# A depthwise 5x5 convolution behind a group norm: patches between swapped and wide blocks, the scale's products on GpSimd, some stores on ScalarE's queue

## The chip, the cores and the metric

The kernel runs on one core of one Trainium2 chip. The metric is the device time of one execution in microseconds. The kernel before takes 2172.21 us, the median of three runs (2171.37 to 2174.21).

## What is computed

The input x has 16 images of 256 channels of 128 x 128, float32. Each is normalised by groups of 8 channels (32 groups, eps 1e-5), convolved channel by channel with a 5 x 5 kernel that has 16 nonzero taps made from 8 weights (each appears once with a plus and once with a minus), and added to x:

```python
def _gn(v, G=32, eps=1e-5):
    g = v.reshape(B_, G, C_ // G, H_, W_)
    m = jnp.mean(g, axis=(2, 3, 4), keepdims=True)
    s = jnp.var(g, axis=(2, 3, 4), keepdims=True)
    return ((g - m) / jnp.sqrt(s + eps)).reshape(v.shape)

x = x + _L0_conv_ref(_gn(x), L0_conv_weight)   # depthwise, 5x5, padding 2
```

## The kernel before

**Tiles.** A step t handles one group of 8 channels (CG) of four images (QB); there are 32 groups times 4 sets of images, T = 128 steps. The step's input lies in one of five slots of `xt` (SBUF, 128 partitions: rows of the image in four blocks of 32). The result is added into the same slot and stored from there. A load or store moves one block of 32 rows of one image: four a (step, image), 16 loads and 16 stores a step, 128 KB each.

**Engines.** Each runs its own program, ordered by semaphores. `in_steps` (L146) writes the first and last steps out and puts those between into a hardware loop whose body holds a fixed number of steps (2 on TensorE and VectorE, 10 on ScalarE, 20 on GpSimd).

- SyncE (L168) stores step t (`store`, L175, which waits for the step's eight adds) and reloads the slot with step t + 5 (`reload`, L170): images 0, 1, 2 stored, 0 reloaded, 3 stored, 1, 2, 3 reloaded.
- ScalarE (L343), in `after_event(t)` (L388): `take_root(t + 1)` (three small activations, L375 to L378, from the totals in PSUM), `make_mean(t + 2)`, one `squares` of t + 2, four `normalize` of t + 1 (L385, into `u`), three more `squares`, four `sum_x` of t + 3 (L353). Each sum or square is an activation with an accumulator read behind it.
- VectorE (L464) per pair of channels p, four pairs a step (`quads`, L508): `from_crossed` of the pair before (two transpositions of "swapped" blocks from PSUM to `z`, L506), at p = 0 `scale_of(t + 1)` (reciprocal L468 and four small products, L470 to L478), `from_wide` (L497) of this pair, `to_patches` (L489) of the pair AHEAD = 3 further on: a transposition of 32 x 32 blocks of `u` into `patches`.
- TensorE (L206) per channel (`channel`, L233): six `to_wide` calls (480 columns each) and six `to_crossed` calls (128 columns each) as 64 x 64 tiles, two matmul records a call. The upper halves of a wide block are done one channel later, those of a crossed block two channels later. `wide` has four banks (one a channel), `crossed` two (one a pair). Ahead of an even channel it waits for its patches and for `wide_kept` (the bank of two pairs ago transposed); ahead of the crossed calls of an even channel for `z_made` (the swapped block of two pairs ago transposed, L261). In channel EVENT = 1 it sums the statistics over the partitions (`total`, L279 to L286): the lower rows between the wide and crossed calls, the upper rows at the channel's end (L273 to L276). They need `sum_x` of t + 3 and `squares` of t + 2, and ScalarE's next `take_root` and `make_mean` need them.
- GpSimd (L429): per channel one `add` of `z` into `xt` (L447), and in every fourth step one `band` product (L441) behind each add, the weights of the next channel group.

**Order around the change.** The swapped block of a step's last pair is transposed at the start of the next step's VectorE program, then come the scale's products. `from_wide` of pair n waits for adds up to 2n - 2, as `z` has four places. `normalize` waits for `shift_made`, the last product. The patches' ring has four pairs.

Of the kernel before, what the change touches and what calls it, by code (L numbers as in the profile page):

```python
# [11 lines left out]
P = 128  # L12
BLK = 32
# [27 lines left out]
AHEAD = 3  # L41

CROSSED = 4

# [4 lines left out]
def preact_conv(nc, x, taps, band_mask, out):  # L49
# [19 lines left out]
    with ExitStack() as ctx:  # L69
# [15 lines left out]
        eps = sb("eps", [P, 1])  # L85
        spare = sb("spare", [P, 1])
# [6 lines left out]
        shift = sb("shift", [P, QB])  # L93

# [11 lines left out]
        stored = [sem(f"stored{b}") for b in range(QB)]  # L106
        consts_in = sem("consts_in")
# [13 lines left out]
        ratio_made = sem("ratio_made")  # L121
        scale_made = sem("scale_made")
# [46 lines left out]
        def _(sp):  # L169
            def reload(t, b):  # L170
                if t + SLOTS < T:
                    sp.wait_ge(stored[b], (t + 1) * 16 * QR)
                    load(sp, t + SLOTS, b)
# [14 lines left out]
            for t in range(T - 1):  # L188
# [4 lines left out]
                store(t, 3)  # L193
# [8 lines left out]
            for b in range(QB):  # L202
                sp.wait_ge(stored[b], (T + 1) * 16 * QR)

        @block.tensor
        def _(pe):  # L206
# [26 lines left out]
            def channel(n, j, c, between=None):  # L233
# [21 lines left out]
                if between is not None:  # L255
# [19 lines left out]
                if between is not None:  # L275
                    between(upper)  # L276
# [11 lines left out]
            def quads(t, j):  # L288
# [12 lines left out]
                for c in range(CG):  # L301
# [12 lines left out]
                    channel(t * CG + c, j, c, statistics if c == EVENT and not last else None)  # L314
# [3 lines left out]
            for turn in range(TURNS):  # L318
# [7 lines left out]
                if turn == 2:  # L326
                    pe.wait_ge(ones_set, 2)
# [16 lines left out]
        def _(act):  # L344
# [26 lines left out]
            def take_root(t, j):  # L371
# [3 lines left out]
                nc.scalar.activation(var, totals[:, 0, :], ACT.Identity, bias=eps[:, :], scale=1.0 / N_ALL)\  # L375
# [5 lines left out]
            def normalize(t, j, b):  # L381
                act.wait_ge(shift_made, t + 1)
                if not isinstance(t, int) or t >= 2:
                    act.wait_ge(patches_made, (t - 1) * PAIRS)
                nc.scalar.activation(u_image(j % 2, b), image(j, b), ACT.Identity,  # L385
                                     scale=scale[:, b:b + 1], bias=shift[:, b:b + 1]).then_inc(u_made, 1)

            def after_event(t, j):  # L388
# [12 lines left out]
                if left >= 3:  # L401
                    for b in range(QB):
                        sum_x(t + 3, j + 3, b)

# [5 lines left out]
            act.wait_ge(ones_set, 2)  # L410
# [12 lines left out]
            in_steps(act, after_event, 5, 2 * SLOTS, 3)  # L423
# [5 lines left out]
        def _(pool):  # L429
# [18 lines left out]

            def quads(t, j):
                for c in range(CG):  # L450
                    add(t, j, c)
# [8 lines left out]
            pool.wait_ge(zeros_set, ZEROS)  # L460
            in_steps(pool, quads, QUADS, QUADS * SLOTS, QUADS)

        @block.vector
        def _(dve):  # L464
            def scale_of(t):
# [3 lines left out]
                dve.wait_ge(inverse_made, t + 1)  # L469
                nc.vector.scalar_tensor_tensor(out=half_p, in0=var, scalar=-0.5, in1=inverse[:, :],  # L470
                                               op0=ALU.mult, op1=ALU.mult).then_inc(half_made, 1)
                dve.wait_ge(half_made, t + 1)
                nc.vector.tensor_tensor(ratio_p, half_p, inverse[:, :], ALU.mult).then_inc(ratio_made, 1)  # L473
                dve.wait_ge(ratio_made, t + 1)
                nc.vector.scalar_tensor_tensor(out=scale[:, :], in0=ratio_p, scalar=1.5, in1=inverse[:, :],
                                               op0=ALU.add, op1=ALU.mult).then_inc(scale_made, 1)
                dve.wait_ge(scale_made, t + 1)
                nc.vector.tensor_tensor(shift[:, :], mean_p, scale[:, :], ALU.mult).then_inc(shift_made, 1)  # L478
# [29 lines left out]
            def quads(t, j):  # L508
                last = isinstance(t, int) and t == T - 1
                for p in range(PAIRS):  # L510
# [101 lines left out]
```

## Time and profile before

| | before |
|---|---|
| median of three runs | 2172.21 us |
| the profiled execution | 2172.82 us |
| its span on the core | 2170.2 us |
| granted TensorE clock, share of full | 0.998 |
| TensorE busy | 98% |
| VectorE, ScalarE busy | 86%, 86% |
| GpSimd busy | 69% |
| moved by DMA | 538.51 MB, mean 248 GB/s |

The busy shares are unions of each engine's records over the span; matmuls overlap and their ends are modelled. Instructions that issue transfers, wait or branch are a sequencer's and aren't counted as busy. The number in brackets behind a row of the timeline is the engine's idle time before it and what ended it. The profiled execution is 0.6 us above the median of the runs.

### The profile page before, as it was taken

The page shows a single profiled execution, that of the slowest core. Times are in us where ns is not written, and L with a number is a line of the kernel's source. Part 1 is how long each engine was busy: PE and PEld are TensorE (multiplying, and loading weights), DVE is VectorE, ACT ScalarE, POOL GpSimd, SP SyncE. Part 2 cuts the span into 40 slices and gives each one's busy share as a digit, 9 for nine tenths or more (in the row PEclk, how much of TensorE's full clock was granted, in tenths as well). Part 3 has the DMA queues.
Part 4 walks back from the last instruction along what each step waited for, and adds up shares of the span by engine and source line. Part 5 has one row for each costly group of instructions (what it writes and reads, how often), then busy time and mean ns, then how long its engine had stood idle before and what let it go on. Part 6 is the DMA issues. An engine that isn't in the chain of part 4 may idle for free.

```text
span 2170.2 us, 74278 instructions
## 1 busy us (share of the span) xinstructions
PE 2121.3 (98%) x25696; PEld 1556.6 (72%) x25696; DVE 1875.1 (86%) x2731; ACT 1865.0 (86%) x3058; POOL 1495.1 (69%) x1285
## 2 busy tenths in 40 slices
PE   6999999999999999999999999999999999999997
PEld 4677777777777777777777777777777777777775
DVE  6888888888888888888888888888888888888886
ACT  5888888888888888888888888888888888889882
POOL 1667777677776677776777766777767777767775
PEclk9999999999999999999999999999999999999999
DMA  9799999999999999999999999999999999999996
GB/s 198 183 252 251 254 254 253 254 255 252 255 252 260 256 251 259 254 253 252 258 255 252 259 253 254 254 254 252 254 257 254 254 251 257 255 253 253 257 239 156
DMA packets 1114708, 538.51 MB, mean 248 GB/s; under 512 B 65968, under 2 KB 1114544, under 8 KB 1114576
## 3 DMA queue, kind: packets, MB, share of 16 engines
q1 hardware_dynamic: 1111040, 535.56, 99.1%
q10 hardware_dynamic: 3536, 1.79, 0.4%
q14 instruction: 122, 1.00, 0.1%
q8 instruction: 10, 0.16, 0.0%
HBM read 268.65 MB, written 268.44 MB: 247 GB/s over the span
## 4 chain that ended last, share of the span: by engine, by line
PE 72%; POOL 14%; issue 10%; ACT 1%; DVE 1%; DMA 1%; POOLq 0%; ACTq 0%; DVEq 0%
PE wide L220 53%; PE crossed L227 17%; POOL xt L447 12%; PE totals L284 2%; POOL bands L441 2%; DMA xt<-x_dram 1%; ACT u L385 0%; ACT unused L367 0%; POOLq L445 0%; DVE z L506 0%; PE wide L324 0%; DVE patches L489 0%; ACT unused L353 0%; ACTq L159 0%; DVE sums L538 0%
## 5 line engine op out<-in xcount | busy, mean ns | idle before, releaser
L220 PE MATMUL wide<-patches,bands 64*64 64x480 f32 x12288 | 1938.3, 572 | 4.4 <-DVE patches L489 2.8
L447 POOL TENSOR_TENSOR xt<-xt,z 128x532 f32<-128x532 f32 x1024 | 1337.6, 1323 | 639.9 <-DVE z L506 639.2
L220 PEld LDWEIGHTS wide<-patches,bands 64*64 64x64 f32 x12288 | 989.2, 132 | 229.2 <-issue 7.7
L227 PE MATMUL crossed<-patches,bands 64*64 64x128 f32 x12288 | 1005.6, 273 | 14.4 <-DVE z L506 1.7
L227 PEld LDWEIGHTS crossed<-patches,bands 64*64 64x64 f32 x12288 | 766.5, 132 | 310.0 <-issue 260.0
L497 DVE STREAM_TRANSPOSE z<-wide 128x960 f32<-128x960 f32 x512 | 605.7, 1183 | 200.7 <-PE wide L220 187.2
L489 DVE STREAM_TRANSPOSE patches<-u 128x1216 f32<-128x1216 f32 x512 | 718.4, 1403 | 1.3 <-ACT u L385 1.2
L367 ACT ACTIVATE unused<-xt,minus_mean 128x1024 f32<-128x1024 f32 x512 | 589.1, 1151 | 22.1
L385 ACT ACTIVATE u<-xt,shift,scale 128x1024 f32<-128x1024 f32 x512 | 594.2, 1233 | 4.4 <-DVE shift L478 3.8
L353 ACT ACTIVATE unused<-xt 128x1024 f32<-128x1024 f32 x504 | 535.4, 1062 | 23.8 <-DMA xt<-x_dram 6.3
L506 DVE STREAM_TRANSPOSE z<-crossed 64x256 f32<-64x256 f32 x1024 | 458.5, 448 | 38.9 <-PE crossed L227 2.7
L375 ACT ACTIVATE stat<-totals,eps 128x4 f32<-128x4 f32 x128 | 30.5, 238 | 211.4 <-PE totals L284 211.4
L441 POOL TENSOR_TENSOR bands<-mask,periods 128x240 f32<-128x240 f32 x256 | 174.4, 682 | 26.7 <-DVE periods L548 26.7
L284 PEld LDWEIGHTS totals<-sums,ones 64*64 64x64 f32 x1040 | 83.9, 133 | 49.1 <-issue 41.2
L284 PE MATMUL totals<-sums,ones 64*64 64x8 f32 (+1 forms) x1040 | 96.0, 196 | 8.6 <-DVE sums L538 6.4
L367 ACT ACTIVATION_READ_ACCUMULATOR unused<-xt,minus_mean 128x1 f32 x512 | 95.7, 187 | 0.0
L353 ACT ACTIVATION_READ_ACCUMULATOR unused<-xt 128x1 f32 x504 | 94.1, 187 | 0.0
L378 ACT ACTIVATE root<-totals,eps 128x4 f32<-128x4 f32 x128 | 32.6, 255 | 0.0
L468 DVE RECIPROCAL inverse<-root 128x4 f32<-128x4 f32 x128 | 22.8, 178 | 9.6 <-ACT root L378 5.8
L470 DVE SCALAR_TENSOR_TENSOR stat<-stat,inverse 128x4 f32<-128x4 f32 x128 | 21.8, 170 | 4.4
L473 DVE TENSOR_TENSOR stat<-stat,inverse 128x4 f32<-128x4 f32 x128 | 21.8, 170 | 4.4
L548 DVE COPY periods<-wide 128x512 f32<-128x512 f32 x20 | 12.4, 684 | 14.3 <-PE wide L324 14.3
(21 smaller groups left out, 126.3 us busy)
## 6 DMA issues: line engine op xcount, KB each, us to landing
xt<-x_dram SPq DMA_DIRECT2D x2040, 128.0 KB, 3.2
out_dram<-xt SPq DMA_DIRECT2D x2032, 128.0 KB, 2.7
out_dram<-xt SPq DMA_DIRECT2D x24, 64.0 KB, 1.9
xt<-x_dram ACTq DMA_DIRECT2D x8, 128.0 KB, 9.2
out_dram<-xt ACTq DMA_DIRECT2D x8, 64.0 KB, 2.1
xt<-taps_dram ACTq DMA_DIRECT2D x4, 48.0 KB
mask<-band_mask_dram ACTq DMA_DIRECT2D x1, 15.0 KB
```

Source lines behind the costliest of these rows:

```text
L220: return nc.tensor.matmul(wide[halves[half], (j * CG + c) % WIDES, 0:WIDE * BLK], weights(c, rows, shift, half), moving(j, c, rows, shift) ...
L227: return nc.tensor.matmul(crossed[halves[1 - half], (j * PAIRS + c // 2) % CROSSINGS, at:at + CROSSED * BLK], weights(c, rows, shift, half ...
L284: mm = nc.tensor.matmul(totals[halves[half], what, :], ones[rows, 0:HP], sums[rows, what, :], start=rows == lower, stop=rows == upper)
L353: nc.scalar.activation(unused[:, :, :], image(j, b), ACT.Identity, accum_out=sums[:, 1, b:b + 1]).then_inc(sum_made, 1)
L367: nc.scalar.activation(unused[:, :, :], image(j, b), ACT.Square, bias=minus_mean[:, j % SLOTS, b:b + 1], accum_out=sums[:, 0, b:b + 1]).th ...
L378: nc.scalar.activation(root[:, :], totals[:, 0, :], ACT.Sqrt, bias=eps[:, :], scale=1.0 / N_ALL)\
L385: nc.scalar.activation(u_image(j % 2, b), image(j, b), ACT.Identity, scale=scale[:, b:b + 1], bias=shift[:, b:b + 1]).then_inc(u_made, 1)
L441: nc.gpsimd.tensor_tensor(made, where, weights, ALU.mult).then_inc(band_made, 1)
L447: nc.gpsimd.tensor_tensor(result, result, z[:, c % ZR, :, 0:OUTW], ALU.add).then_inc(added, 1)
L489: nc.vector.transpose(patches[:, (j * PAIRS + p) % RING, :, 1:1 + BLK], src).then_inc(patches_made, 1)
L497: nc.vector.transpose(z[:, at:at + 2, 0:WIDE, :], wide[:, 2 * p % WIDES:2 * p % WIDES + 2, 0:WIDE * BLK])\
L506: nc.vector.transpose(z[to, at:at + 2, WIDE:NBLK, :], made).then_inc(z_made, 1)
```

## The change

VectorE's order within a pair becomes swapped, patches, wide, and the patches are made two pairs ahead (AHEAD = 2). The reciprocal stays on VectorE (`invert_root`); the products move to GpSimd (`scale_of` there), ahead of the add of channel SCALE = 6, where `stat` lies in SBUF now (GpSimd's operands), ScalarE writes -0.5 (var + eps) instead of var + eps, and the factor 1.5 is added by a product step of its own, so there are five. The four stores of image 3 of each step go out on ScalarE's queue one step later, one behind each `sum_x`, with semaphores by slot, and SyncE's reload of image 3 waits for those. ScalarE's hardware loop holds 20 steps instead of 10. TensorE's totals of the upper rows are issued in channel 2 behind its first wide call instead of at channel 1's end. At the start, `scale_of(0)` and `scale_of(1)` stand behind GpSimd's eight bands.

```diff
-AHEAD = 3
+AHEAD = 2
+SCALE = 6
...
-        stat = ctx.enter_context(nc.psum_tensor("stat", [P, 512 // QB, QB], F32))
-        var, mean_p, half_p, ratio_p = (stat[:, j, :] for j in range(4))
+        minus_half_var, mean_p, half_p, ratio_p = (stat[:, j, :] for j in range(4))
...
             def reload(t, b):
                 if t + SLOTS < T:
-                    sp.wait_ge(stored[b], (t + 1) * 16 * QR)
+                    if b < QB - 1:
+                        sp.wait_ge(stored[b], (t + 1) * 16 * QR)
+                    else:
+                        sp.wait_ge(last_stored[t % SLOTS], (t // SLOTS + 1) * 16 * QR)
                     load(sp, t + SLOTS, b)
...
                 reload(t, 0)
-                store(t, 3)
                 reload(t, 1)
...
                 if lead:
                     to_wide(j, c, lower, 0, 1, start=True)
+                if between is not None and c == EVENT + 1:
+                    between(upper)
...
-                if between is not None:
+                if between is not None and c == EVENT:
                     between(lower)
...
-                if between is not None:
-                    between(upper)
...
+            def store_last(t, j, i):
+
+                if i == 0:
+                    act.wait_ge(added, (t + 1) * CG)
+                g = (t - j) // QUADS + j // QUADS
+                q = QUADRANTS[i]
+                act.dma_start(out_q[g, j % QUADS, QB - 1, q], image(j, QB - 1)[q * BLK:(q + 1) * BLK])\
+                    .then_inc(last_stored[j % SLOTS], 16)
...
-                if left >= 3:
-                    for b in range(QB):
+                for b in range(QB):
+                    if left >= 3:
                         sum_x(t + 3, j + 3, b)
+                    if not isinstance(t, int) or t > 0:
+                        store_last(t - 1, j - 1, b)
...
-            in_steps(act, after_event, 5, 2 * SLOTS, 3)
+            in_steps(act, after_event, 5, QUADS * SLOTS, 3)
...
+            def scale_of(t):
+                if isinstance(t, int) and t == 0:
+                    pool.wait_ge(ones_set, 4)
+                pool.wait_ge(root_made, t * 3 + 3)
+                pool.wait_ge(inverse_made, t + 1)
+                nc.gpsimd.tensor_tensor(half_p, minus_half_var, inverse[:, :], ALU.mult).then_inc(half_made, 1)
+                pool.wait_ge(half_made, t + 1)
+                nc.gpsimd.tensor_tensor(ratio_p, half_p, inverse[:, :], ALU.mult).then_inc(ratio_made, 1)
+                pool.wait_ge(ratio_made, t + 1)
+                nc.gpsimd.tensor_tensor(half_p, ratio_p, three_halves[:, :], ALU.add).then_inc(factor_made, 1)
+                pool.wait_ge(factor_made, t + 1)
+                nc.gpsimd.tensor_tensor(scale[:, :], half_p, inverse[:, :], ALU.mult).then_inc(scale_made, 1)
+                pool.wait_ge(scale_made, t + 1)
+                nc.gpsimd.tensor_tensor(shift[:, :], mean_p, scale[:, :], ALU.mult).then_inc(shift_made, 1)
+
             def quads(t, j):
                 for c in range(CG):
+                    if c == SCALE and not (isinstance(t, int) and t >= T - 2):
+                        scale_of(t + 2)
                     add(t, j, c)
...
             pool.wait_ge(zeros_set, ZEROS)
+            scale_of(0)
+            scale_of(1)
...
                     if p == 0 and not last:
-                        scale_of(t + 1)
-                    from_wide(t, p)
+                        invert_root(t + 1)
+
                     if not (last and ahead >= PAIRS):
                         to_patches(t + ahead // PAIRS, j + ahead // PAIRS, ahead % PAIRS)
+                    from_wide(t, p)
...
```

## Rows read from the trace of the kernel before

**Rows 1.** The page's first part: busy time and share of each engine.

```profile
PE 2121.3 (98%) x25696; PEld 1556.6 (72%) x25696; DVE 1875.1 (86%) x2731; ACT 1865.0 (86%) x3058; POOL 1495.1 (69%) x1285
```

**Rows 2.** Waits: engine, line <- releaser: us in total, times, longest.

```profile
ACT stat L375 <- PE totals L284: 211.4, 128, 6.2
...
ACT unused L353 <- DMA xt<-x_dram: 6.3, 2, 3.6
```

**Rows 3.** Timeline of SyncE's issues, 999.93 to 1019: start, us, operation, count.

```profile
1005.59 5.95 SPq L159 DMA_DIRECT2D xt<-x_dram  x12
...
1011.58 6.26 SPq L178 DMA_DIRECT2D out_dram<-xt  x12
```

**Rows 4.** One line's instructions, L375 in 200 to 2000: min/median/max, first and last start.

```profile
L375 ACT ACTIVATE stat<-totals,eps x109: 238/238/239, 210.7 to 1996.4; 128x4 f32<-128x4 f32 x109
```

**Rows 5.** Timeline of ScalarE, 1004 to 1021.

```profile
1004.28 0.24 ACT L375 ACTIVATE stat<-totals,eps 128x4 f32<-128x4 f32 x1 [1.57 <-PE totals L284]
...
1006.11 4.64 ACT L385 ACTIVATE u<-xt,shift,scale 128x1024 f32<-128x1024 f32 x4
...
1018.04 1.07 ACT L353 ACTIVATE unused<-xt 128x1024 f32<-128x1024 f32 x1
...
1019.01 0.19 ACT L353 ACTIVATION_READ_ACCUMULATOR unused<-xt 128x1 f32 x1
...
1020.84 0.24 ACT L375 ACTIVATE stat<-totals,eps 128x4 f32<-128x4 f32 x1 [1.64 <-PE totals L284]
```

**Rows 6.** Timeline of ScalarE, the late root and the one after it.

```profile
624.39 0.24 ACT L375 ACTIVATE stat<-totals,eps 128x4 f32<-128x4 f32 x1 [2.34 <-PE totals L284]
...
640.40 0.24 ACT L375 ACTIVATE stat<-totals,eps 128x4 f32<-128x4 f32 x1 [1.08 <-PE totals L284]
```

**Rows 7.** Timeline of VectorE, 1004 to 1015.

```profile
1004.01 0.93 DVE L506 STREAM_TRANSPOSE z<-crossed 64x256 f32<-64x256 f32 x2
...
1004.97 0.18 DVE L468 RECIPROCAL inverse<-root 128x4 f32<-128x4 f32 x1
...
1006.40 1.18 DVE L497 STREAM_TRANSPOSE z<-wide 128x960 f32<-128x960 f32 x1 [0.46 <-POOL xt L447]
...
1007.51 1.40 DVE L489 STREAM_TRANSPOSE patches<-u 128x1216 f32<-128x1216 f32 x1
...
1008.94 0.93 DVE L506 STREAM_TRANSPOSE z<-crossed 64x256 f32<-64x256 f32 x2
...
1010.06 1.18 DVE L497 STREAM_TRANSPOSE z<-wide 128x960 f32<-128x960 f32 x1 [0.19 <-PE wide L220]
...
1012.67 0.93 DVE L506 STREAM_TRANSPOSE z<-crossed 64x256 f32<-64x256 f32 x2
...
1014.37 1.18 DVE L497 STREAM_TRANSPOSE z<-wide 128x960 f32<-128x960 f32 x1 [0.77 <-PE wide L220]
```

**Rows 8.** Timeline of TensorE, the end of channel 1 and the start of channel 2.

```profile
1003.96 0.28 PE L284 MATMUL totals<-sums,ones 64*64 64x8 f32 x4
...
1004.27 1.61 PE L220 MATMUL wide<-patches,bands 64*64 64x480 f32 x10
```

**Rows 9.** The page's groups: GpSimd's products; mean ns behind the busy time.

```profile
L447 POOL TENSOR_TENSOR xt<-xt,z 128x532 f32<-128x532 f32 x1024 | 1337.6, 1323 | 639.9 <-DVE z L506 639.2
...
L441 POOL TENSOR_TENSOR bands<-mask,periods 128x240 f32<-128x240 f32 x256 | 174.4, 682 | 26.7 <-DVE periods L548 26.7
```

**Rows 10.** Timeline of GpSimd, 1005 to 1008.

```profile
1005.01 2.60 POOL L447 TENSOR_TENSOR xt<-xt,z 128x532 f32<-128x532 f32 x2 [1.12 <-DVE z L506]
```

**Rows 11.** Timelines of SyncE and ScalarE at the start: issues of both queues.

```profile
2.66 4.75 SPq L159 DMA_DIRECT2D xt<-x_dram  x8
...
2.81 4.45 ACTq L159 DMA_DIRECT2D xt<-x_dram  x8
```

**Rows 12.** Timelines of GpSimd and ScalarE at the start: bands, first normalisation.

```profile
29.23 5.10 POOL L441 TENSOR_TENSOR bands<-mask,periods 128x240 f32<-128x240 f32 x8 [26.68 <-DVE periods L548]
...
31.26 4.65 ACT L385 ACTIVATE u<-xt,shift,scale 128x1024 f32<-128x1024 f32 x4 [2.49 <-DVE shift L478]
```

More of the change, by code:

```diff
@@ L85, in preact_conv @@
         eps = sb("eps", [P, 1])
+        minus_half_eps = sb("minus_half_eps", [P, 1])
+        three_halves = sb("three_halves", [P, QB])
         spare = sb("spare", [P, 1])
@@ L93, in preact_conv @@
         shift = sb("shift", [P, QB])
+        stat = sb("stat", [P, 4, QB])
         scratch = xt[:, SLOTS - 1].rearrange("p c w -> p (c w)")[:, 0:TURNS * 2 * P + C]
@@ L101, in preact_conv @@
         totals = ctx.enter_context(nc.psum_tensor("totals", [P, 512 // QB, QB], F32))
-        stat = ctx.enter_context(nc.psum_tensor("stat", [P, 512 // QB, QB], F32))
-        var, mean_p, half_p, ratio_p = (stat[:, j, :] for j in range(4))
+        minus_half_var, mean_p, half_p, ratio_p = (stat[:, j, :] for j in range(4))
         loaded = [[sem(f"loaded{k}_{b}") for b in range(QB)] for k in range(SLOTS)]
         stored = [sem(f"stored{b}") for b in range(QB)]
+        last_stored = [sem(f"last_stored{k}") for k in range(SLOTS)]
         consts_in = sem("consts_in")
@@ L121, in preact_conv @@
         ratio_made = sem("ratio_made")
+        factor_made = sem("factor_made")
         scale_made = sem("scale_made")
@@ L201, in _ @@
                     store_half(sp, b, half)
-            for b in range(QB):
+            for b in range(QB - 1):
                 sp.wait_ge(stored[b], (T + 1) * 16 * QR)
+            sp.wait_ge(stored[QB - 1], 2 * 16 * QR)
+            for t in range(T - 1 - SLOTS, T - 1):
+                sp.wait_ge(last_stored[t % SLOTS], (t // SLOTS + 1) * 16 * QR)
         @block.tensor
@@ L313, in quads @@
                     pe.nop(nofuse=True)
-                    channel(t * CG + c, j, c, statistics if c == EVENT and not last else None)
+                    channel(t * CG + c, j, c, statistics if not last else None)
             pe.wait_ge(consts_in, 16 * (QR + 1))
@@ L326, in _ @@
                 if turn == 2:
-                    pe.wait_ge(ones_set, 2)
+                    pe.wait_ge(ones_set, 4)
                     pe.wait_ge(sum_made, QB)
@@ L374, in take_root @@
                     act.wait_ge(shift_made, t)
-                nc.scalar.activation(var, totals[:, 0, :], ACT.Identity, bias=eps[:, :], scale=1.0 / N_ALL)\
+                nc.scalar.activation(minus_half_var, totals[:, 0, :], ACT.Identity, bias=minus_half_eps[:, :], scale=-0.5 / N_ALL)\
                     .then_inc(root_made, 1)
@@ L400, in after_event @@
                         squares(t + 2, j + 2, b)
-                if left >= 3:
-                    for b in range(QB):
+                for b in range(QB):
+                    if left >= 3:
                         sum_x(t + 3, j + 3, b)
+                    if not isinstance(t, int) or t > 0:
+                        store_last(t - 1, j - 1, b)
             for q in range(QR):
@@ L409, in _ @@
             load(act, 0, 3)
-            act.wait_ge(ones_set, 2)
+            act.wait_ge(ones_set, 4)
             nc.scalar.activation(spare[:, :], ones[:, 0:1], ACT.Sqrt)
@@ L464, in _, with invert_root @@
         def _(dve):
-            def scale_of(t):
+            def invert_root(t):
                 dve.wait_ge(root_made, t * 3 + 3)
                 nc.vector.reciprocal(inverse[:, :], root[:, :]).then_inc(inverse_made, 1)
[L469 to L478, printed above, removed]
             def to_patches(t, j, p):
@@ L550, in _ @@
             sum_of(1, 0)
-            scale_of(0)
+            invert_root(0)
             for b in range(1, QB):
```

2 lines of the change are left out of this document (added).

## The prediction, made before the change had run

> **What bounds the kernel now.** The busy shares come first [rows 1]: TensorE has work in 98% of the span, GpSimd in 69%. A union of overlapping, modelled matmuls at 98% doesn't say that the array streams at its best, so I go on to who waits for whom [rows 2]: 211.4 us of ScalarE for TensorE's totals, and only 6.3 us for loads, in two waits. So transfers hide, although SyncE issues almost without a break: twelve stores take 6.26 us and twelve loads 5.95 us [rows 3], 0.522 and 0.496 us each, which makes 16 x 0.522 + 16 x 0.496 = 16.3 us for the 32 transfers of one step (one channel group of 8, four images). A step takes (1996.4 - 210.7) / 108 = 16.53 us [rows 4].
>
> Two loops run in that step, and both are nearly closed.
>
> The **statistics loop** [rows 5]. ScalarE takes the root at 1004.28, begins the four normalisations at 1006.11, that is 1.84 us later, ends its last sum at 1019.01 + 0.19 = 1019.20 (13.09 us on), and then waits until 1020.84 for totals that need this very sum: 1.64 us. This wait isn't all latency. Where a late root (2.34 us of waiting) used up the slack, the next wait was 1.08 us [rows 6]. So the loop closes in 1.84 + 13.09 + 1.08 = 16.0 us: 0.5 us below the step, not the bound today, but next in line.
>
> The **TensorE-VectorE loop** [rows 7]. VectorE does swapped, wide, patches, swapped, ... The swapped block begins at 1008.94, just as the patches before it end (1007.51 + 1.40), not when TensorE was ready. It has only two PSUM banks, so TensorE stalls on a late one, and this is what paces the kernel. Without a late block, a swapped block begins at 1012.67 and the wide one at 1014.37, 1.70 us after it, of which 0.77 us is waiting. The wide blocks of 1006.40 and 1010.06 lie 3.66 us apart: two channels of TensorE undisturbed. Four such pairs are 14.6 us, so some 1.9 us of the 16.53 are stalls.
>
> **The change, part by part.**
>
> *Order on VectorE, with patches two pairs ahead rather than three.* Work per step stays the same. The patches (1.43 us to the next operation, 1007.51 to 1008.94) move into the time in which VectorE waited for the wide block, so swapped blocks come on time. The price: the wide block now begins 0.96 (1004.01 to 1004.97) + 1.43 = 2.39 us after its swapped one instead of 1.70. TensorE's second next pair waits for it, since there are four wide banks. Its loop: first wide matmul at 1004.27 [rows 8], wide block ready at 1006.40, 2.13 later; the swapped block that follows is ready 3.66 - 1.64 = 2.02 after that (1.70 less the stall of about 0.06 left in it). Then 2.39, the wide transposition 1.18, and about 0.15 for the signal: 2.13 + 2.02 + 2.39 + 1.18 + 0.15 = 7.87 us for two pairs, 15.7 us a step, with the reciprocal (0.2) and the totals (0.1) 16.0 us. So this loop, alone, would save 0.5 us a step. The patches of the next image need its normalisation; they now come a pair later in the order, which loosens that wait. It costs nothing.
>
> *Totals' upper half after the next channel's first wide call, not at a channel's end.* Now the upper matmuls start at 1003.96, with the array nearly empty, and the next channel's first at 1004.27 [rows 8]. The stop of about 0.3 us goes. But the totals then lie behind that channel's waits and one call: I price their arrival at 0 to 0.3 us later and take 0.1, since the two calls overlap in different rows of the array. The reciprocal that needs the root waits for the swapped block anyway (below), and starts at 1004.97, 0.69 us after ScalarE began its three small activations; VectorE's reciprocal is no waiter of weight, so I take about 0.2 us of that as spare: 0.1 costs nothing, and only what is beyond 0.2 would count.
>
> *Four products of VectorE become five on GpSimd.* VectorE gets back some 0.8 us a step, of which about half was before a wait. On GpSimd no such small product appears. A band product of 240 elements takes 0.682 us and an add of 532 takes 1.323 [rows 9]. The line through both gives 0.641 / 292 = 2.2 ns an element and 0.16 us for a product of 4. Each waits for the one before. An operation that follows its own engine's comes 0.03 us behind it (VectorE, 1004.01 + 0.93 to 1004.97 [rows 7]), a hand-over from VectorE to GpSimd, 1004.94 to 1005.01 [rows 10], takes about 0.08. So a step of the chain is 0.19 to 0.24; I take 0.22, near the middle. The ends by the nearest rows: two adds end 2.60 us after the first began, 0.04 less than two durations, so 0.12 if nothing is lost between products; and a band product at its full 0.68.
> [...]
>
> Where this lies: on the statistics loop. With the wait at its shortest the totals reach ScalarE together with the swapped block of the last pair, whose start lies about 0.25 us before the root's (1004.01 and 1004.28 [rows 5, 7]). VectorE's reciprocal follows it by 0.96 and takes 0.18; GpSimd begins 0.08 later; five products need 5 x 0.22 - 0.06 = 1.04; ScalarE starts 0.04 later: -0.25 + 0.96 + 0.18 + 0.08 + 1.04 + 0.04 = 2.05 us from root to normalisation instead of 1.84. The last two adds of the group are queued behind the chain on GpSimd and come 1.3 us later; the wide block that waits for them comes 3.7 us after, and GpSimd has 31% free. In every fourth step, with the bands, it has little left, which I count at nothing.
>
> *The last image's stores on ScalarE's queue.* SyncE issues 28 instead of 32: 12 x 0.522 + 16 x 0.496 = 14.2 us a step, so it can follow a step of 16.0. On ScalarE each issue takes 0.5: eight took 4.45 us at the start [rows 11]. They stand behind the sums, 1.07 us and 0.19 for the accumulator each [rows 5], and an issue is work of the sequencer; no row shows one beside a running activation. Bounds: nothing, or three in series, 3 x 0.5 = 1.5 us a step (the fourth falls into the wait for totals). I take nothing: the issue of 0.5 us fits beside the 1.26 us of the sum that runs, if the sequencer goes ahead of the engine at all, and this is a choice that no row backs. The wait for the adds stands ahead of them: the adds of that group begin at 1005.01 and even with the chain before them end near 1009, while the four sums begin some 5 us before 1019.2. SyncE's reload of image 3 now waits for ScalarE's stores. From 1009 SyncE issues twelve stores and twelve loads first, 6.3 + 6.0 us, and comes to that reload at 1021.3; ScalarE's last store leaves by 1019.2, so a wait is short if there is one, and SyncE has 1.8 us to spare in a step of 16.
> The Trainium skill's Perfetto Trace Analysis ("DMA Instruction — HWDGE (DVE, Sync)") says that a sequencer locks the descriptor generator while it issues, so that the two queues would take turns. The trace speaks against it: eight issues in 4.75 us on SyncE and eight in 4.45 us on ScalarE at the same time [rows 11]. With turns SyncE's queue would set 16.3 us a step as today, 5 us in all above my sum.
>
> *ScalarE's loop of 20 steps instead of 10.* The late roots [rows 6] come every tenth step, some 0.9 us late, half of it absorbed today. In a loop bound by ScalarE all of it would count, at half the rate: 0.9 / 20 = 0.04 us a step.
>
> *Start.* Scale 0 now comes after the bands on GpSimd: 29.23 + 5.10 = 34.33, with products 35.4, where normalisation began at 31.26 [rows 12]. The first patches wait for it and TensorE for them, up to 4.2 us. Two patches before VectorE's sums instead of three give back some: I count 2.5 us of 0 to 4.
>
> **The sum.** New step: 2.05 + 13.09 + 1.08 + 0.04 = 16.26 us. TensorE-VectorE needs 16.0, SyncE 14.2, so the statistics loop becomes the bound and half of the order's gain is used. Over 124 steps (128 without the first and last few) 124 x (16.53 - 16.26) = 33.5 us less, 2.5 more at the start. The profiled execution took 2172.8 us (span 2170.2 and 2.6 around it), 0.6 above the median of the runs: 2172.8 - 33.5 + 2.5 = 2141.8, by the median 2141. Its own range is 2120 to 2162.
>
> **The rivals.** *Fast products* (chance 0.15): a chain step below 0.17 us; then the TensorE-VectorE loop sets 16.0 us a step and 124 x 0.53 = 66 us go: 2109. For it speaks that adds even overlap a little.
> *Slow products* (0.17, slower than before): GpSimd's step in a dependent chain is 0.28 us or more rather than 0.22. Each 0.01 us costs 5 x 124 x 0.01 = 6 us; at 0.38 (0.16 more for each) a step takes 17.06 and the kernel 2172.8 + 124 x 0.53 + 2.5 = 2241, at 0.31 it takes 16.71 and the kernel 2198. From 0.27 on the gain is gone. For it speaks that five hand-overs are on the closed loop; against it that GpSimd answered VectorE in 0.08.
> *Issues in series on ScalarE* (0.08): 1.5 us a step on the loop, 17.76: 2328. It turns the sign from 0.09 us an issue on (three of them against 0.27).
> *The order doesn't do what it says* (0.05): the later wide block stalls TensorE as long as the late swapped one did, and a step stays at 16.5: 2170 to 2176.
> The rest, 0.55, is the forecast.
>
> **Numbers.** The time is the forecast's, 2141. The range takes in fast products and slow ones up to 0.31: 2105 to 2205, with about 0.15 outside. A measurement of this kernel can tell 0.2%, 4 us. Faster 0.69 (forecast, fast products less a little), within it 0.06, slower 0.25.
>
> **What would show it.** ScalarE's wait for totals falls from 1.6 to about 1.1 us, and the normalisations begin about 2.05 us after the root and wait for GpSimd's shift: the statistics loop is the bound. If that wait stays above 1.3 us, the other loop bounds, and the order was mispriced. The products' mean and spacing on GpSimd say which rival on them holds. Swapped transpositions should begin without TensorE stalling for them; VectorE's waits for wide blocks nearly vanish. Issues on ScalarE within the sums, with sums still 1.18 us apart, show them hidden. SyncE should now wait for adds. Wrong would be: sums further apart, waits for loads or a slower root to root than 16.5 us.

## The result, and the profile after

The change makes the kernel slower. It takes 2233.44 us, the median of five runs (2232.21 to 2235.63), against 2172.21; the ratio is 1.028, with a 95% interval of 1.0266 to 1.0294. The forecast was 2141, its range 2105 to 2205: sign and range missed. The profiled execution took 2233.77 us, with a span of 2231.2 at a granted clock of 0.998.

One line's instructions of the kernel after, for the three activations' first (L386, which was L375), 210 to 1996: name, count, shortest, median and longest ns, first and last start:

```profile
L386 ACT ACTIVATE stat<-totals,minus_half_eps x105: 263/264/265, 222.2 to 1988.5; 128x4 f32<-128x4 f32 x105
```

A step takes (1988.5 - 222.2) / 104 = 16.98 us, where it took 16.53 [rows 4]. 124 x 0.45 = 56 us of the 61 are in the steady steps, the rest mostly at the start. The waits of the kernel after (us in total, times, longest):

```profile
POOL stat L476 <- DVE inverse L508: 356.8, 127, 16.1
DVE z L536 <- PE crossed L238: 329.2, 380, 2.4
ACT stat L386 <- PE totals L295: 210.6, 123, 5.4
...
PE totals L295 <- ACT unused L364: 70.6, 123, 1.3
DVE inverse L508 <- ACT root L389: 45.8, 127, 4.9
ACT u L396 <- POOL shift L484: 36.1, 116, 6.9
```

VectorE now waits for swapped blocks, TensorE waits for ScalarE's last sum in nearly every step (123 times), ScalarE waits for the shift and then for the totals. Each engine in the ring root, products, normalisation, sums, totals waits for the one before it, and the page has TensorE at 94% instead of 98%:

```profile
PE 2106.0 (94%) x25696; PEld 1539.1 (69%) x25696; DVE 1784.3 (80%) x2221; ACT 1877.0 (84%) x3058; POOL 1609.9 (72%) x1925
```

So the statistics loop (root, products, normalisations, sums, totals, next root) is the bound, as forecast, but it is longer than forecast. Its timeline on ScalarE, 1000 to 1022, answers to [rows 5] (start, duration, and in brackets the idle time before and what ended it):

```profile
1003.13 0.26 ACT L386 ACTIVATE stat<-totals,minus_half_eps 128x4 f32<-128x4 f32 x1 [1.70 <-PE totals L295]
...
1005.28 4.66 ACT L396 ACTIVATE u<-xt,shift,scale 128x1024 f32<-128x1024 f32 x4 [0.23 <-POOL shift L484]
...
1013.88 0.32 ACTq L405 DMA_DIRECT2D out_dram<-xt  x1
1014.85 1.07 ACT L364 ACTIVATE unused<-xt 128x1024 f32<-128x1024 f32 x1
1014.98 0.32 ACTq L405 DMA_DIRECT2D out_dram<-xt  x1
...
1016.04 1.06 ACT L364 ACTIVATE unused<-xt 128x1024 f32<-128x1024 f32 x1
...
1018.19 0.19 ACT L364 ACTIVATION_READ_ACCUMULATOR unused<-xt 128x1 f32 x1
1019.97 0.26 ACT L386 ACTIVATE stat<-totals,minus_half_eps 128x4 f32<-128x4 f32 x1 [1.59 <-PE totals L295]
```

Root to normalisation is 1005.28 - 1003.13 = 2.15 us (forecast 2.05), from there to the end of the last sum at 1018.38 are 13.10 (forecast 13.09), and then ScalarE waits 1.59 (in alternate steps 1.70; forecast 1.08). Together 16.84, and 16.95 in the alternate step. TensorE at the same place:

```profile
1018.52 0.28 PE L295 MATMUL totals<-sums,ones 64*64 64x8 f32 x4 [0.56 <-ACT unused L364]
...
1018.93 0.56 PE L231 MATMUL wide<-patches,bands 64*64 64x480 f32 x1
...
1019.12 0.28 PE L295 MATMUL totals<-sums,ones 64*64 64x8 f32 x4
1019.34 0.56 PE L231 MATMUL wide<-patches,bands 64*64 64x480 f32 x1
```

The upper rows' totals end at 1019.12 + 0.28 = 1019.40 in the records, and yet ScalarE starts only at 1019.97. The wide call issued ahead of them began at 1018.93. A call leaves two records; I take the one that begins 0.41 us later for its second, and that ends at 1019.34 + 0.56 = 1019.90, which is about where ScalarE is let go. (The ends of matmul records are modelled, so these rows suggest this reading and don't prove it; e5 tests it.) Over all steps from 205 to 1995 us, the median time from the last totals record's end to ScalarE's start is 0.56 us here and 0.04 in the kernel before. GpSimd's products, 1003 to 1006:

```profile
1003.93 0.20 POOL L476 TENSOR_TENSOR stat<-stat,inverse 128x4 f32<-128x4 f32 x1 [1.58 <-DVE inverse L508]
1004.21 0.20 POOL L478 TENSOR_TENSOR stat<-stat,inverse 128x4 f32<-128x4 f32 x1
...
1005.05 0.20 POOL L484 TENSOR_TENSOR shift<-stat,scale 128x4 f32<-128x4 f32 x1
```

They take 0.20 us and start 0.28 apart, where I had 0.22: the chain is 4 x 0.28 + 0.20 = 1.32 us, not 1.04.

The **theories** of the first four runs: (A) the totals' signal comes only when the wide call issued ahead of them is through, and this lengthens the loop; (B) the products on GpSimd alone carry the loss; (C) VectorE's order loses. The later runs letter their theories anew, each in its own text, and e5 tests a further rival: the totals are late because channel 2's waits stand ahead of them. What came out is that the late totals and the chain both lie on the closed loop, each enough by itself to turn the sign.

### The profile page after: what moved, and what is told of

Same layout as the page of the kernel before. It is cut to its first block, busy times and chain, and to the rows that moved or that the text cites. A ratio compares the mean times of both kernels' runs of the same rounds, so it can differ in the third digit from the quotient of the medians.

```text
span 2231.2 us, 75572 instructions
## 1 busy us (share of the span) xinstructions
PE 2106.0 (94%) x25696; PEld 1539.1 (69%) x25696; DVE 1784.3 (80%) x2221; ACT 1877.0 (84%) x3058; POOL 1609.9 (72%) x1925
## 4 chain that ended last, share of the span: by engine, by line
ACT 43%; issue 28%; PE 11%; ACTq 10%; POOL 6%; DVE 1%; DMA 1%; POOLq 0%; DVEq 0%
ACT u L396 20%; ACT unused L378 14%; ACTq L405 8%; ACT unused L364 6%; PE totals L295 5%; PE crossed L238 3%; PE wide L231 3%; ACT stat L386 1%; POOL stat L480 1%; POOL stat L478 1%; POOL stat L476 1%; POOL scale L482 1%; POOL shift L484 1%; DVE inverse L508 1%; ACT root L389 1%
## 5 line engine op out<-in xcount | busy, mean ns | idle before, releaser
L231 PE MATMUL wide<-patches,bands 64*64 64x480 f32 x12288 | 1982.2, 572 | 25.1 <-DVE z L527 9.2
L231 PEld LDWEIGHTS wide<-patches,bands 64*64 64x64 f32 x12288 | 954.3, 132 | 304.1 <-issue 116.9
L238 PE MATMUL crossed<-patches,bands 64*64 64x128 f32 x12288 | 1058.9, 273 | 0.0
L519 DVE STREAM_TRANSPOSE patches<-u 128x1216 f32<-128x1216 f32 x512 | 739.9, 1445 | 16.1 <-ACT u L396 4.3
L527 DVE STREAM_TRANSPOSE z<-wide 128x960 f32<-128x960 f32 x512 | 584.3, 1141 | 3.1 <-POOL xt L469 1.7
L476 POOL TENSOR_TENSOR stat<-stat,inverse 128x4 f32<-128x4 f32 x128 | 25.8, 202 | 356.8 <-DVE inverse L508 356.8
L386 ACT ACTIVATE stat<-totals,minus_half_eps 128x4 f32<-128x4 f32 x128 | 33.8, 264 | 226.5 <-PE totals L295 210.6
L295 PEld LDWEIGHTS totals<-sums,ones 64*64 64x64 f32 x1040 | 59.8, 133 | 182.6 <-issue 174.0
L480 POOL TENSOR_TENSOR stat<-stat,three_halves 128x4 f32<-128x4 f32 x128 | 25.9, 203 | 10.0
L478 POOL TENSOR_TENSOR stat<-stat,inverse 128x4 f32<-128x4 f32 x128 | 25.9, 202 | 10.0
L484 POOL TENSOR_TENSOR shift<-stat,scale 128x4 f32<-128x4 f32 x128 | 25.6, 200 | 10.0
```

The lines of the kernel that those rows point to most:

```text
L231: return nc.tensor.matmul(wide[halves[half], (j * CG + c) % WIDES, 0:WIDE * BLK], weights(c, rows, shift, half), moving(j, c, rows, shift) ...
L238: return nc.tensor.matmul(crossed[halves[1 - half], (j * PAIRS + c // 2) % CROSSINGS, at:at + CROSSED * BLK], weights(c, rows, shift, half ...
L295: mm = nc.tensor.matmul(totals[halves[half], what, :], ones[rows, 0:HP], sums[rows, what, :], start=rows == lower, stop=rows == upper)
L519: nc.vector.transpose(patches[:, (j * PAIRS + p) % RING, :, 1:1 + BLK], src).then_inc(patches_made, 1)
L527: nc.vector.transpose(z[:, at:at + 2, 0:WIDE, :], wide[:, 2 * p % WIDES:2 * p % WIDES + 2, 0:WIDE * BLK])\
```

## The experiments

All ratios are against the kernel before, run between them (medians 2172.8 to 2173.3 us). "Step" is the mean between roots from about 210 to 1990 us in the profiled execution; for e7, e8 and e12 that execution took 2164, 2135 and 2164 us, so e8's step belongs to a faster execution than its median.

| kernel | us | ratio, 95% interval | step |
|---|---|---|---|
| e1 after, totals back | 2205.33 | 1.0144 [1.0127, 1.0161] | 16.78 |
| e2 after, products back | 2205.15 | 1.0145 [1.0128, 1.0162] | 16.79 |
| e3 before, totals moved | 2187.30 | 1.0063 [1.0047, 1.0080] | 16.66 |
| e4 before, order only | 2169.23 | 0.9985 [0.9975, 0.9995] | 16.49 |
| e5 after, totals ahead of the wide call | 2204.03 | 1.0144 [1.0128, 1.0161] | 16.76 |
| e6 after, totals and products back | 2166.47 | 0.9965 [0.9953, 0.9978] | 16.50 |
| e7 e1 and a second square as cover | 2163.56 | 0.9886 [0.9805, 0.9967] | 16.47 |
| e8 e7 and a loop of 60 steps | 2162.67 | 0.9949 [0.9933, 0.9966] | 16.22 |
| e9 before, products on GpSimd only | 2207.21 | 1.0161 [1.0144, 1.0178] | 16.76 |
| e10 before, stores and loop only | 2178.57 | 1.0025 [1.0014, 1.0036] | 16.59 |
| e11 after, scale 0 ahead of the bands | 2230.95 | 1.0270 [1.0253, 1.0288] | 16.99 |
| e12 e8 and scale 0 ahead of the bands | 2157.31 | 0.9926 [0.9910, 0.9943] | 16.49 |

**e1_totals_back.** The kernel after with the upper rows' totals at the end of channel 1 again:

```diff
-                if between is not None and c == EVENT + 1:
-                    between(upper)
...
+                if between is not None and c == EVENT:
+                    between(upper)
```

> The changed kernel with only the totals' upper half back at the end of channel 1. Theory A (the totals' signal comes only when the wide call issued ahead of them has ended, and this lengthens the loop through ScalarE): ScalarE's wait for totals falls from 1.6-1.7 us to about 1.1, the root then comes earlier than the swapped block, the reciprocal waits for that block instead, and a step falls from 16.98 to about 16.6 us: 2190 us. Theory B (the products on GpSimd alone carry the loss): the wait shortens but the step stays above 16.85, 2220 us or more. Theory C (VectorE's order is what loses): no change, 2233 us.

28 us come back, less than theory A said: typical steps are 16.66 to 16.68 us, near its 16.6, but the five at the turns of ScalarE's loop take 18.7 to 19.5. ScalarE, 1003 to 1023:

```profile
1005.86 0.26 ACT L386 ACTIVATE stat<-totals,minus_half_eps 128x4 f32<-128x4 f32 x1 [1.05 <-PE totals L295]
...
1008.38 4.65 ACT L396 ACTIVATE u<-xt,shift,scale 128x1024 f32<-128x1024 f32 x4 [0.59 <-POOL shift L484]
```

The wait falls by 0.6, to the 1.05 to 1.07 that I had forecast. But root to normalisation grows from 2.15 to 2.52, and VectorE shows why:

```profile
1005.80 0.93 DVE L536 STREAM_TRANSPOSE z<-crossed 64x256 f32<-64x256 f32 x2 [1.55 <-PE crossed L238]
1006.76 0.18 DVE L508 RECIPROCAL inverse<-root 128x4 f32<-128x4 f32 x1
```

The reciprocal stands behind a swapped block that begins only 0.06 ahead of the root. Its chain reads -0.06 + 0.96 + 0.18 + 0.08 + 1.32 + 0.04 = 2.52: the forecast's own sum, with 0.06 for its 0.25 and 1.32 for its 1.04. In the kernel after, with its root 0.6 later, the swapped block is over in time and the reciprocal waits for the root instead. So the move of the totals costs 0.6 and gives 0.37 back.

**e2_products_back.** The kernel after with the four products on VectorE behind the reciprocal, and their operands in PSUM, as before:

```diff
-                        invert_root(t + 1)
-
+                        scale_of(t + 1)
...
-                    if c == SCALE and not (isinstance(t, int) and t >= T - 2):
-                        scale_of(t + 2)
```

> The changed kernel with only the four small products back on VectorE, between the swapped block and the patches, and their tile back in PSUM. Theory A: normalisations begin 1.84 us after the root instead of 2.15, but the products now lie ahead of the patches and the wide block, for which TensorE waits, so a step stays near 16.9 us; the start gives back some 5 us: 2225 to 2235 us. Theory B: a step falls by the 0.31 us, to 16.65, and the kernel to about 2190 us.

Between both theories' numbers: 28 us come back. Typical steps are 16.64 to 16.68 us, which is B's 16.65 in the loop; A's stall, from products that hold back the patches and the wide block, doesn't show. Root to normalisation is 1.84 us and the wait 1.73, so the late totals alone hold the loop at 1.84 + 13.08 + 1.73 = 16.65 us. Each of the two costs 28 us on top of the other.

**e3_totals_moved.** The kernel before with the one move:

```diff
                 if lead:
                     to_wide(j, c, lower, 0, 1, start=True)
+                if between is not None and c == EVENT + 1:
+                    between(upper)
...
-                if between is not None:
-                    between(upper)
```

> The kernel before with only the totals' upper half moved behind channel 2's first wide call. Theory A: the signal comes 0.5 to 0.6 us later, which is as much as that loop had to spare (16.0 against a step of 16.53), so the step grows only by 0 to 0.15 us, 2172 to 2190 us, with ScalarE's wait at 1.6 us or more and TensorE now waiting for sums. If the move itself is harmless (theories B and C): 2165 to 2172 us, as TensorE's stop at channel 1's end is gone, and the last totals matmul to root stays 0.24 us.

Theory A holds: +14.5 us and a wait of 1.70, with steps of 16.54 and 16.62 us. It is half of what the move costs in the kernel after, as the kernel before had slack in this loop (0.37 us, see below).

**e4_order_only.** The kernel before with VectorE's new order:

```diff
-AHEAD = 3
+AHEAD = 2
...
-                    from_wide(t, p)
                     if not (last and ahead >= PAIRS):
                         to_patches(t + ahead // PAIRS, j + ahead // PAIRS, ahead % PAIRS)
+                    from_wide(t, p)
```

> The kernel before with only VectorE's order changed (swapped, products, patches, wide) and patches two pairs ahead. Theory A: the order helps the pairs 1 to 3, but in pair 0 the four products push the wide block back by 0.8 us more, and TensorE waits for it; a step of about 16.6 us, 2175 to 2185 us. Theory C (the order itself loses): 2200 us or more, with TensorE waiting for wide blocks in every pair. If the order pays fully, SyncE's 32 issues hold the step at 16.3 to 16.5: 2145 to 2170 us.

Theory A missed: no step is held at 16.6 by the products in pair 0. Steps without disturbance take 16.31 to 16.35 us, 0.2 less than before, but the mean is 16.49, and the kernel gains 4 us, at the upper end of what the last sentence expected. Its waits name the new limit, which was 6.3 us in two waits [rows 2]:

```profile
ACT unused L353 <- DMA xt<-x_dram: 25.4, 47, 3.2
```

SyncE's 32 issues of 16.3 us are a bound as soon as a step is shorter.

**e5_ahead_of_wide.** As e1, but with the totals in channel 2, ahead of its first wide call and behind its waits:

```diff
+                if between is not None and c == EVENT + 1:
+                    between(upper)
                 if lead:
                     to_wide(j, c, lower, 0, 1, start=True)
-                if between is not None and c == EVENT + 1:
-                    between(upper)
```

> The changed kernel with the totals' upper half issued ahead of channel 2's first wide call instead of behind it; still in channel 2 and behind its waits. Theory A (the signal of a matmul is held back by the wide call issued ahead of it): the time from the last totals matmul to the root falls from 0.77 to 0.24 us, ScalarE's wait from 1.6-1.7 to about 1.15, a step and the time as with the half back in channel 1 (e1): 16.67 us a step, 2200 to 2208 us. Rival (the waits at channel 2's start, for patches and wide banks, make it late): the wait stays at 1.6 us and the time at 2233 us.

It takes e1's time. TensorE and ScalarE of e5:

```profile
1004.63 0.23 PE L295 MATMUL totals<-sums,ones 64*64 64x8 f32 x2
1004.65 0.61 PE L231 MATMUL wide<-patches,bands 64*64 64x480 f32 x1
1004.68 0.23 PE L295 MATMUL totals<-sums,ones 64*64 64x8 f32 x2
```

```profile
1004.96 0.26 ACT L386 ACTIVATE stat<-totals,minus_half_eps 128x4 f32<-128x4 f32 x1 [1.05 <-PE totals L295]
```

The totals end at 1004.68 + 0.23 = 1004.91 and ScalarE starts 0.05 us later, although wide matmuls run by then; in the kernel after it was 0.57 later. Over all steps the medians are 0.04 and 0.56, and 0.57 in e3 and 0.50 in e2, which have the wide call ahead too. The rival with channel 2's waits falls. What counts is whether a wide call is issued *ahead* of the totals: their signal then comes at about the end of that call, whatever their own record says.

**e6_both_back.** e1's and e2's edits together; of the change remain the order, the stores and ScalarE's loop of 20 steps.

> The changed kernel with both the totals' upper half and the four products back; what is left of the change is VectorE's order, the stores on ScalarE's queue and the loop of 20 steps. If the losses of e1 and e2 (28 us each) are two terms of one loop, both go: the step becomes that of the order alone where SyncE doesn't hold it (e4: 16.33 us) and the late step at each turn of ScalarE's loop (2.1 us in 20, 0.10) stays: 2150 to 2162 us. If they are one loss seen twice (either cures it), 2200 us.

Faster than before by 0.35%, but less than expected: typical steps are 16.32 to 16.35 us, the mean 16.50. No wait for loads disturbs it; what does are five late roots. L381 of e6 in 200 to 2000, its idle time by what ended it (us, times):

```profile
  PE totals L290: 152.4, 104
  issue: 18.3, 5
```

"Issue" stands for no releaser that the profile shows. The five are 20 steps apart: ScalarE's own loop turning, 3.7 us of idle each instead of 1.4, and behind four of them the next step is 17.9 too.

**e9_products_only.** The kernel before with `scale_of` on GpSimd, as in the change, and nothing else.

> The kernel before with one part of the change alone: the reciprocal stays on VectorE, the products are five operations on GpSimd ahead of the add of channel 6, as in the kernel after; order, totals, stores and loops as before. Theory A (the chain's 0.3 us count only where the statistics loop is the bound): here that loop is 16.0 + 0.3 = 16.3 us, still below the 16.53 of the TensorE-VectorE loop, which gains as VectorE has 0.8 us less to do; root to normalisation about 2.1 us, a step 16.35 to 16.55, with some 5 us more at the start 2155 to 2180. Rival B (the chain costs its 0.3 us wherever it stands): 124 x 0.3 = 37 us more, 2205 to 2215.

Rival B's time, though not by its reason: this part alone makes the kernel 34 us slower. ScalarE of e9:

```profile
1005.89 0.26 ACT L380 ACTIVATE stat<-totals,minus_half_eps 128x4 f32<-128x4 f32 x1 [1.05 <-PE totals L289]
...
1008.43 4.66 ACT L390 ACTIVATE u<-xt,shift,scale 128x1024 f32<-128x1024 f32 x4 [0.61 <-POOL shift L467]
```

2.54 + 13.10 + 1.06 = 16.70 us. I had expected 2.1 from the row of the kernel after, where the root is late; with the totals on time it is 2.54, near e1's 2.52, and the loop is above the old step. So A had the structure right (the loop decides) and the loop's length wrong: 16.3 expected, 16.70 measured.

**e10_stores_only.** The kernel before with image 3's stores on ScalarE's queue and its loop of 20 steps.

> The kernel before with the stores of image 3 on ScalarE's queue behind its sums and ScalarE's loop of 20 steps; all else as before. Theory A (the issues are hidden beside the sums, and the loop's turns cost half as often): sums 1.18 us apart, 2165 to 2176. Rival B (the store's wait for the adds or the issues hold ScalarE back by 0.1 us a step or more): 2180 to 2200.

5 us slower, above theory A's range and below B's. Steps are 16.49 and 16.56 as before, and sums stay 1.18 apart, so the issues are hidden. The rise is in the turns of the loop: five steps of 18.2 to 18.9 us, each followed by one of 16.0. Before, eleven turns cost 0.1 to 1.0 each. Fewer turns were dearer ones.

**e11_scale_early.** The kernel after with its first products ahead of the bands:

```diff
+            scale_of(0)
             for c in range(CG):
                 band(0, 0, c)
             pool.wait_ge(zeros_set, ZEROS)
-            scale_of(0)
```

> The kernel after with one edit: at the start, scale 0 stands ahead of GpSimd's eight bands instead of behind them. Theory A (the start's loss is that first normalisation waits for the bands): the first normalisation starts near 31.3 us, the fourth root 3 to 5 us earlier than at 85.2, 2228 to 2231. Rival B (the start is bound by VectorE's order or by the products): the fourth root within 1 us of 85.2, 2232 to 2234.

Theory A: the first normalisation starts at 31.76 instead of 35.51 us, and the fourth root at 80.49 instead of 85.19; the time falls by 2.5 us.

**A faster version.** If the chain is on the loop, work of ScalarE that doesn't need the scale can cover it. e7 puts a second square ahead of the normalisations, e8 makes ScalarE's loop three times as long, e12 adds e11's edit:

```diff
                     squares(t + 2, j + 2, 0)
+                    squares(t + 2, j + 2, 1)
...
-                    for b in range(1, QB):
+                    for b in range(2, QB):
                         squares(t + 2, j + 2, b)
```

> The changed kernel with the totals' upper half back and ScalarE's second square ahead of the normalisations, so that the 2.5 us from root to normalisation are covered by work (3.1 us of it). If the products' latency on GpSimd lies on the loop through ScalarE: the loop closes in 14.93 + 1.18 = 16.1 us, the TensorE-VectorE loop needs 15.9 to 16.0 with only the reciprocal in it, so a typical step is 16.1, with the loop's turn 16.2: 2130 to 2142 us. If the products cost in another way (GpSimd's adds late, TensorE waiting for wide banks): above 2180 us.

> The same as e7 with 60 steps in ScalarE's hardware loop instead of 20, so two turns instead of six. If each turn costs the some 2 us by which its step is late, 4 turns less give 6 to 9 us against e7. If the late steps come from the length of the body (its instructions fetched), no gain or a loss.

> The kernel after with the totals of the upper rows back at channel 1's end, ScalarE's second square ahead of the normalisations, ScalarE's loop of 60 steps, and scale 0 ahead of the bands at the start. Theory A (what each gave alone adds up): 3 to 5 us below the two levels of the run without the last edit, so 2131 to 2159. Rival B (the transfers set the end of both levels): 2135 or 2163 as without it.

The loop does get shorter: undisturbed steps are 15.96 to 16.05 us in all three, 74 of e8's 111 in the profiled execution, 48 of e7's 109 and 30 of e12's 109. But executions fall on two levels, and most lie above the 2130 to 2142 us expected of e7. e7's four took 2133 once and 2163 to 2167 otherwise, e8's five 2135 once and 2160 to 2163 otherwise; e12's four took 2155 to 2164. (The ratio of e7 and its wide interval carry its one execution of 2133.) The 6 to 9 us expected of e8's longer loop don't show in the medians, 2162.67 against 2163.56; e12's median is 5 us below e8's, near its theory A. ScalarE's waits, first of e8's profiled execution (2135 us), then of e12's (2164 us):

```profile
ACT unused L364 <- DMA xt<-x_dram: 31.1, 44, 3.4
```

```profile
ACT unused L364 <- DMA xt<-x_dram: 64.3, 97, 2.7
```

Loads are what is late now, more often on the slower level. SyncE's issues say why. Those of e12, 1000 to 1030:

```profile
1007.54 8.95 SPq L187 DMA_DIRECT2D out_dram<-xt  x12
1016.54 7.91 SPq L165 DMA_DIRECT2D xt<-x_dram  x16
1024.49 6.02 SPq L187 DMA_DIRECT2D out_dram<-xt  x9
```

From one step's first store to the next's are 16.95 us in this stretch, without a pause, where the prediction had 14.2 for these 28 issues. Single stores take over twice the usual 0.45 to 0.48 us: 1.17 at 1009.61, with an issue of ScalarE at 1009.90 beside it. From 205 to 1995 us SyncE has 424 stores of more than 0.7 us in e7 and 426 in e12, but 265 (and 103 such loads) in e8's faster execution, and 6 (and 79 loads) in the kernel after. So with the loop covered, SyncE's queue is the next bound. Of the long stores of e7 and e12 two thirds have an issue of ScalarE beside them and a third has none; what makes an issue long, and why one execution has more of them than another, stays open. By its median e12, 0.7% faster than before, is the best version measured, though its executions overlap e8's.

## Why the prediction was wrong

The sum was 2.05 + 13.09 + 1.08 + 0.04 = 16.26 us a step; measured are 2.16 + 13.10 + 1.72 = 16.98 as means. 124 x 0.72 = 89 us are nearly the whole miss of 92.

- *What bounds* was right: before the change VectorE's order alone is worth 0.2 us an undisturbed step (e4), so the TensorE-VectorE loop held the kernel, and after it the statistics loop sets the step. The closed length of 16.0 us was not right. It adds a root to normalisation of 1.84 us, read behind a wait of 1.57, to a wait of 1.08. At the row that has the wait of 1.08, the root at 640.40 [rows 6], the kernel before shows (VectorE, 638 to 642, and ScalarE, 638 to 648)

```profile
640.34 0.93 DVE L506 STREAM_TRANSPOSE z<-crossed 64x256 f32<-64x256 f32 x2
...
642.39 4.66 ACT L385 ACTIVATE u<-xt,shift,scale 128x1024 f32<-128x1024 f32 x4
```

Root to normalisation is 1.99 us there, and the loop closes at 1.99 + 13.09 + 1.08 = 16.16 us: 0.37 us of slack, and not 0.53. (The step of 16.01 from 624.39 to 640.40 has a late root at its start and the shortest wait at its end, so it mixes the two in the same way.)
- *Totals' arrival* is the **step that failed** first: priced at 0.1 us, from bounds of 0 to 0.3, "since the two calls overlap in different rows of the array", and then at nothing. It is 0.6 (1.05 to 1.07 in e1 against 1.59 to 1.70). By their records the matmuls did overlap; what came late was the signal. I had priced the work, and the loop waits for the semaphore. The 0.2 us of slack before the reciprocal was 0.37, so 0.23 a step remained, 28 us (after against e1).
- *The products on GpSimd* are the **second**: 2.05 us from root to normalisation. With totals on time it is 2.52 (e1) and 2.54 (e9). 0.28 of it is the chain, 0.28 us a product against my 0.22. The other 0.19 is the -0.25 for the start of the swapped block: I took it from a row with a wait of 1.57 [rows 5, 7], in which the root wasn't at its earliest, and added it to a loop that I had closed with a wait of 1.08. At that wait it is -0.06, as the row at 640.34 above had shown before the change ran: with it the sum gives 16.45 us a step and 2165 us, a gain of 7 us in place of 31. With the chain's 0.28 on top the part makes a loop of 16.67 to 16.70 and a loss, as e9 shows.
- The rival *slow products* named the right mechanism and the right point (0.27 to 0.28), but by its price a step of 0.28 gives only 2179; both steps above are needed for 2233. Its 2241, for 0.38 a product, is near by chance: no run shows 0.16 more a product. The line through the two longer products gave 0.16 for a small one; it takes 0.20, with 0.08 to the next.
- *The order on VectorE* was right in direction: its waits for wide blocks fall from 187 us to 1.4 with the order alone (e4). Its size was too large, and its 0.15 us "for the signal" had no row. I had 16.0 for the loop with the products gone from VectorE; with them there it is 16.32 to 16.35 (e4, e6), with them gone no more than 15.97 (e7). I hadn't worked out the first case, in which it gives only 0.2.
- *Issues on ScalarE* were right: 0.32 us each beside a running sum, with the sums 1.19 us apart (1014.85, 1016.04). SyncE had room, as forecast: its twelve stores begin after a pause of 2.1 us in the kernel after. But its 28 issues take 6.01 + 9.28 = 15.3 us there and not 14.2, and this room is gone in e7 and e12.

```profile
999.87 6.48 SPq L165 DMA_DIRECT2D xt<-x_dram  x11
1008.47 6.01 SPq L187 DMA_DIRECT2D out_dram<-xt  x12
1014.52 9.28 SPq L165 DMA_DIRECT2D xt<-x_dram  x16
```

- *ScalarE's loop*: 5 us in all were forecast. Five roots came 1.2 to 1.9 late, 7.6 us together; the turn of the longer loop costs more than that of the shorter one, so "half the rate" didn't halve it.
- *The start*: 2.5 us forecast of 0 to 4. The fourth root is 6.9 us later than before (85.19 against 78.33), of which 4.7 go with the bands (e11) and the rest fits the longer steps; of the 4.7, 2.5 us are left in e11's time.

Parts alone: order -4 us, totals +14.5, products +34, stores and loop +5. That is +50 of the +61 together. The totals' move costs 28 us where the loop has no slack against 14.5 where it has some, which is about the rest; this is worked out, and no run tests it by itself.

## What to carry to other kernels

When an edit is to relieve one of two nearly equal loops, write out the other loop at its shortest wait, with every offset read at that same point; an offset from a row with slack doesn't belong in it. Here the row at the shortest wait was in the trace before the change ran, and the smaller gain could have been read from it. Price a moved result by when its signal is given, not by when its work is done: what is issued ahead of it on the same engine may hold it. And an operation moved to an idle engine costs its latency in full when a closed loop runs through it; independent work of the waiting engine, put into the gap, is the cheaper cure, until the next queue fills up.

## What was unexpected of the hardware

A matmul's signal is held back when a longer call is issued ahead of it in other rows of the array: 0.57 us from the end of the totals' records to the waiting activation in the kernel after, 0.05 with the totals ahead of the call (e5). That the order of issue is the cause was shown; how the array does it was not.

A dependent product of four elements a partition on GpSimd takes 0.20 us, 0.28 from start to start.

The turn of ScalarE's hardware loop shows as idle time without a releaser, 3.2 us each in the kernel after and 3.7 in e6 where 1.1 to 1.7 is usual. A body of 60 steps (e8) leaves one such wait between 200 and 2000 us instead of five.

An issue on ScalarE's queue took 0.32 us. Of SyncE's sixteen loads beside three of these in the kernel after (9.28 us together), the first two took 1.14 and 0.97 us (1014.52 and 1015.71) and the others 0.45 to 0.53; ScalarE's issues of 1014.98 and 1016.17 lie beside the two long ones, but those of 1013.88 and 1017.35 lie beside issues of 0.47 and 0.48. The Trainium skill's Perfetto Trace Analysis ("DMA Instruction — HWDGE (DVE, Sync)") has the sequencers take turns. By that an issue of SyncE would be up to 0.32 us longer wherever one of ScalarE's falls. These rows have both more than that and nothing, and the eight and eight issues at the start [rows 11] overlap at 0.59 and 0.56 us each, so they bear it out in part at most.
